# Three long attentions: value buffers set up in the third period, and identity products on TensorE while the pipeline fills

**Trace summary.** One profiled execution on the slowest core, in us unless ns is written; L12 is line 12 of the kernel. 1 busy time (PEld: TensorE's weight loads), 2 busy tenths in 40 slices (PEclk: granted clock), 3 DMA queues, 4 the chain that ended last, 5 costly groups with the idle time before them and its releaser, 6 DMA issues. The chain is left out here.

```text
span 1405.2 us, 43668 instructions
## 1 busy us (share of the span) xinstructions
PE 1193.4 (85%) x15329; PEld 941.9 (67%) x15334; DVE 1102.5 (78%) x2811; ACT 726.8 (52%) x1748; POOL 631.9 (45%) x1044
## 2 busy tenths in 40 slices
PE   2899999997997778969999999869999999615857
PEld 2677777775886666757777777658888888512323
DVE  4788888873997886558888888759999998594976
ACT  1455555553442222225554555447777777486854
POOL 3677777764226661042222223045555555146326
PEclk9999999998999558989999999969999999957977
DMA  8999000000110115410000000000000000010003
GB/s 274 375 343 320 0 0 0 1 3 24 42 41 15 63 70 158 140 35 17 15 11 15 15 15 2 2 23 18 15 15 15 15 15 10 10 55 1 1 16 104
DMA packets 80782, 81.07 MB, mean 58 GB/s; under 512 B 5616, under 2 KB 77040, under 8 KB 80368
## 3 DMA queue, kind: packets, MB, share of 16 engines
q1 hardware_dynamic: 70704, 65.75, 14.4%
q0 software_dynamic: 3072, 8.39, 1.8%
q10 hardware_dynamic: 6912, 5.71, 1.2%
HBM read 31.87 MB, written 47.97 MB: 57 GB/s over the span
## 5 line engine op out<-in xcount | busy, mean ns | idle before, releaser
L498 DVE TENSOR_REDUCE l1x_neg_max<-l1x_scores 128x4 f32<-128x512 f32 x128 | 82.1, 684 | 19.4 <-PE l1x_scores L359 19.4
L498 DVE TENSOR_REDUCE l0a_neg_max<-l0a_scores 128x4 f32<-128x512 f32 x128 | 79.5, 684 | 20.7 <-PE l0a_scores L371 20.6
L807 POOL TENSOR_SCALAR_AFFINE_SELECT l0a_probs_t<-l0a_probs_t 128x512 f32<-128x512 f32 x128 | 95.3, 745 | 0.0
L135 POOL TENSOR_TENSOR l1a_var_eps<-l1a_mean_var,eps 128x1 f32<-128x1 f32 x32 | 6.1, 191 | 191.1 <-DVE l1a_mean_var L129 191.1
L794 POOL TENSOR_TENSOR l0a_by_sin<-l0a_qk,tables 128x256 f32<-128x256 f32 x64 | 57.2, 915 | 76.0 <-DVE l0a_qk L590 76.0
L498 DVE TENSOR_REDUCE l1a_neg_max<-l1a_scores 128x4 f32<-128x512 f32 x128 | 79.3, 681 | 7.2 <-PE l1a_scores L371 7.2
L513 DVE TENSOR_TENSOR l1a_probs_t<-l1a_probs_t,tables 128x512 f32<-128x512 f32 x128 | 82.3, 685 | 0.9 <-ACT l1a_probs_t L664 0.9
L664 ACT ACTIVATE l0a_probs_t<-l0a_scores 128x512 f32<-128x512 f32 x128 | 69.8, 613 | 21.7 <-PE l0a_scores L399 21.7
L664 ACT ACTIVATE l1a_probs_t<-l1a_scores 128x512 f32<-128x512 f32 x128 | 66.1, 603 | 21.7 <-PE l1a_scores L399 21.7
L794 POOL TENSOR_TENSOR l1x_by_sin<-l1x_qk,l_rope 128x256 f32<-128x256 f32 x64 | 45.0, 724 | 59.8 <-ACT l1x_qk L705 59.8
L664 ACT ACTIVATE l1x_probs_t<-l1x_scores 128x512 f32<-128x512 f32 x128 | 66.7, 637 | 1.2 <-PE l1x_scores L399 1.2
(11 more groups left out here) (400 smaller groups left out, 3989.8 us busy)
## 6 DMA issues: line engine op xcount, KB each, us to landing
rows_in<-zeros SPq DMA_DIRECT2D x16, 2048.0 KB, 17.4
l0f_xn<-rows_in SPq DMA_DIRECT2D x39, 128.0 KB, 2.2
rows_out<-l0f_y ACTq DMA_DIRECT2D x39, 128.0 KB, 1.8
l0x_c_t<-in_ctx_t SPq DMA_DIRECT2D x32, 128.0 KB, 2.1
l1x_c_t<-in_ctx_t SPq DMA_DIRECT2D x32, 128.0 KB, 2.1
out<-x_all SPq DMA_DIRECT2D x8, 512.0 KB, 2.9
x_all<-in_x SPq DMA_DIRECT2D x1, 3584.0 KB, 13.1
L_experts_sb<-in_L_experts SPq DMA_DIRECT2D x1, 2048.0 KB, 10.9
```

Of the source, the lines that this page charges most:

```text
L498: dve.tensor_reduce(neg_max[:, g, :], score_banks[g][:].rearrange("p (j s) -> p j s", j=4), axis=AX.X, op=ALU.max, negate=True).then_inc(m ...
L807: pool.affine_select(probs_t[:, g, :, :], probs_t[:, g, :, :], [[0, 4], [1, S]], ALU.is_ge, 0.0, base=0, channel_multiplier=-1).then_inc(z ...
```

**Starting point.**

| what | before |
|---|---|
| median of 3 runs | 1403.44 us |
| the profiled execution's own time | 1406.93 us |
| its span | 1405.2 us |
| its mean granted TensorE clock | 0.912 of full speed |
| TensorE busy (matmul) | 1193.4 us, 85% |
| VectorE busy | 1102.5 us, 78% |
| ScalarE busy | 726.8 us, 52% |
| GpSimd busy | 631.9 us, 45% |

**Computes.**

```python
x = x + _L0_attn_ref(_layernorm(x), ...)                     # l0a: 16 heads of 16, rope, causal
x = x + _L0_xattn_ref(_layernorm(x), ctx_1024, ctx_1024, ...)
x = x + _L0_ffn_ref(_layernorm(x), ...)                      # 8 experts, top 1
x = x + _L1_attn_ref(_layernorm(x), ...)                     # l1a: 16 heads of 16, window of 64
x = x + _L1_xattn_ref(_layernorm(x), ctx_1024, pos, pos, ...)  # l1x: 16 heads, rms norm, rope
x = x + _L1_ffn_ref(_layernorm(x), ...)

# inside each of the three attentions of 16 heads
scores = jnp.einsum('bhsd,bhtd->bhst', q, k) * SCALE
weights = jax.nn.softmax(scores + mask, axis=-1)
out = jnp.einsum('bhst,bhtd->bhsd', weights, v)
```

**Patch.** VectorE: the clearing of the value buffers (and of `neg_max_parts`) becomes a function `values_ready`, called in period 2 instead of period 0: at its very start in l1x (`late`), behind the norm statistics in l0a, and behind `next_norm` in l1a. TensorE: a function `keep_busy(n)` issues n products of the identity with itself (128x128, float32) into the last bank of scores, which no score uses in periods 0 to 3. It is called at the start of period 1 (6 in l0a and l1x, 14 in l1a), at the start of period 2 (4 in each), after `project_v` of period 2 (8 in l0a, 6 in l1x, 4 in l1a), in l0a alone after `turn_qk` of period 2 (4) and after `project_v` of period 3 (6). `rotated` is true in l0a and l1x, `late` in l1x, `x_split` in l0a, `ahead` in l1a and l1x.

```diff
+            def keep_busy(n):
+                for _ in range(n):
+                    pe.matmul(score_banks[HG - 1][:, 0:P], k.ident[:], k.ident[:], start=True, stop=True,
+                              skip_group_check=True)
...
             def body(t, phase, live):
+                filling = isinstance(t, int) and t < SC
+                if filling and t == XN:
+                    keep_busy(6 if rotated else 14)
+                if filling and t == PR:
+                    keep_busy(4)
                 if live(SC):
                     scores(t - SC, (phase - SC) % 2)
...
                 if live(PR):
                     project_v(t - PR, (phase - PR) % 2)
+                if filling and t == PR:
+                    keep_busy(8 if x_split else 6 if late else 4)
+                if filling and t > PR and x_split:
+                    keep_busy(6)
                 if live(PV):
                     project_out(t - PV)
                 if live(PR) and rotated and not late:
                     turn_qk(t - PR)
+                    if filling and t == PR:
+                        keep_busy(4)
...
+            def values_ready():
+                dve.memset(neg_max_parts[:].bitcast(F32), 0.0)
+                dve.memset(v[:], 0.0).then_inc(v_ready, 1)
+                dve.wait_ge(v_ready, 1)
+                dve.memset(v[:, :, :, HD:HD + 1], 1.0).then_inc(v_ready, 1)
+
             def body(t, phase, live):
                 par, xp = phase % 2, (phase - XN) % 2
-                if isinstance(t, int) and t == 0:
-                    dve.memset(neg_max_parts[:].bitcast(F32), 0.0)
-                    dve.memset(v[:], 0.0).then_inc(v_ready, 1)
-                    dve.wait_ge(v_ready, 1)
-                    dve.memset(v[:, :, :, HD:HD + 1], 1.0).then_inc(v_ready, 1)
+                first_values = isinstance(t, int) and t == PR
+                if first_values and late:
+                    values_ready()
...
                     norm_statistics(dve, norm, k, x, t, par)
+                if first_values and not ahead:
+                    values_ready()
...
                 if not rotated:
                     next_norm(t, phase, live)
+                    if first_values:
+                        values_ready()
```

**Effect.** The edit saved 0.56% of the run time.

The changed kernel takes 1397.28 us (median of 6 runs, 1395.77 to 1398.1), the kernel before 1404.84 us (median of 6 runs, 1403.13 to 1408.24). The ratio is 0.9944, 95% interval 0.9932 to 0.9956: about 7.9 us less (0.0056 x 1405), between 6.2 and 9.6 us. The two profiled executions lie further apart than that, 1406.93 and 1397.5 us: the one before is 2.1 us above its kernel's median. So a sum of differences between the two profiles comes out somewhat too large.

A forecast was written before the change was run, and what follows sets the result against it. In the filling periods a chain from norm over projections to first scores was taken to set the time, no engine being full. Terms 2.4 + 1.4 + 0.5 + 2.5 + 1 + 0.5 = 8.3 us, cut to 7: 1396.5 us, range 1393 to 1401.

The forecast's parts named there:

- Whether the gain is over 0.5%: Whole kernel: chance 0.48 of faster by over 0.5%, 0.48 of within 0.5%, 0.04 of slower by over 0.5%.
- The first attention: l0a: clearing off VectorE's start gives 2.4 us; clock kept up through periods 2 to 4 gives 2.5 us.
- in l0a all 2.4 us come off: l0a: clearing costs nothing in period 2, where VectorE idles 2.74 us, so its full 2.4 us is saved.
- The windowed attention: l1a: about 0.5 us from the clearing, as second normalised rows already wait for GpSimd; 0.5 us from the clock.
- GpSimd's reciprocal root: Named for l1x as hidden behind the memset, leaving about 1.4 us; in l1a rows wait 0.53 us for GpSimd behind gathers.
- the 14 products end too early: l1a: the 14 starting products are over well before the first rows come, so the clock gives only 0.5 us.
- The last attention: l1x: about 1.4 us from the clearing, moved into a 4.29 us VectorE idle, and 1 us from the clock.
- Laid into gaps, they should delay nothing.: TensorE: identity products take some 0.13 us each at full clock, twice that at half, in gaps where TensorE waits.
- The way to a slower time: Filling periods: products outrun gaps at half clock, delay transposes while the clock falls, eating the memset's gain: some 1405 us.

**Why the prediction was right, and where its parts were wrong.**

The main cause of the measured outcome is TensorE's clock. While the pipeline of an attention fills, TensorE has gaps, and its granted clock falls to half in them. The identity products in the gaps keep it up: in the first attention it is 1.00 from 25 to 35 us where it was 0.85 and 0.50. With the products alone the kernel takes 1401.13 us against 1405.82 us (ratio 0.9959, 5.8 us less by the ratio, 4.7 us by the medians); with the moved clearing alone 1403.85 us (0.9987, 1.8 us less); with both 1397.28 us (0.9944, 7.9 us less). With products of 8 columns in place of 128 at the same places the time was 1403.25 us (0.9982) and the clock stayed at 0.64 to 0.68 in the first attention, so the work done, and not the mere presence of the instructions, counts. The Trainium skill, in TensorE: Matmul & The Clock Gate, section "What's actually happening", has the slow clock as the default from which activity releases the engine. The traces agree: the first products of the first attention, behind an idle TensorE, take 2.90 us for 12 instructions, and 15 us later 12 of them take 1.50 us.

Point by point:

- **The time.** 1396.5 us was forecast, in a range of 1393 to 1401 us; 1397.28 us was measured. The terms added up to 8.3 us and were cut to 7 us for what other engines take back; 7.9 us came. (The forecast was counted from 1403.44 us, the median of the first three runs before; the median of six is 1404.84 us.) That it came so close is partly luck: by the runs with one half alone the clearing was put too high (4.3 us, against 1.8 us) and the clock too low (4.0 us, against 5.8 us), and these errors nearly cancel. Whether the gain is over 0.5%, on which the forecast put even chances, stays open too (0.56%, interval 0.44 to 0.68%).
- **The first attention, forecast at 2.4 us for the clearing and 2.5 us for the clock, together 4.9 us.** This was right in its mechanism and its size. The first softmax sum came at 47.7 us in place of 53.0 us, 5.3 us earlier, and at 47.6 or 47.7 us in the profiles of three more runs with the moved clearing and full products there. The first normalised rows gave 2.5 us of it. From the transposes of the second sequence's rows until VectorE takes up their projection it was 3.25 us before and 1.85 us after; from the transposes ahead of the first scores to their first maximum 2.87 and 2.13 us. The faster projection of the first sequence (its middle pair took 1.05 us before and 0.62 us after) brings nothing, since the moved clearing keeps VectorE busy until 1.1 us after it is over.
- **The step that failed is to count "in l0a all 2.4 us come off" apart from the clock.** With the moved clearing alone the first normalised rows did come 2.5 us earlier, but only 1.8 us were left at the first softmax sum. TensorE was at half clock from 30 to 40 us, and the first scores, which start there, took 2.09 us instead of 1.68 us, the transposes ahead of them 1.12 us instead of 0.66 us. Beside the products, which hold the clock up, all of it arrives: 50.2 us with the products alone, 47.7 us with both. In the whole kernel the clearing was worth 1.8 us by itself (0.6 to 3.0), where 4.3 us had been forecast, and about 2.1 us on top of the products (0.9959 less 0.9944, times 1405).
- **The windowed attention, forecast at 0.5 us for the clearing and 0.5 us for the clock.** In the profile it passed on 0.3 us (from its first statistics to those of the next attention, 317.5 us before and 317.2 us after), which is less than one profile can show: the stage of experts just ahead of it has the same code in all kernels and took between 143.7 and 146.1 us. I had named GpSimd's reciprocal root as the next wait. It is the gathered row: VectorE waited 1.83 us for it, and 2.89 us in the run with the moved clearing alone. Its gather is issued behind the first root on GpSimd, at 603.23 us before and 597.26 us after, 6.0 us earlier, which is no more than the whole attention had moved; the row is taken up 4.6 us after the first statistics in both. That the 14 products end too early was right: they end 3.9 us before the first transposes, and the first projection still takes 3.62 us at half clock. With none in this attention the kernel took 1398.8 us (ratio 0.9938), by the ratio not to be told from the change.
- **The last attention, forecast at 1.4 us for the clearing and 1.0 us for the clock.** Its filling took 33.1 us before, 31.6 us with the moved clearing alone and 30.0 us with the change. The products outside the first attention, windowed and last together, were worth about 3 us by the ratios, where 1.5 us had been forecast. What I left out is that the clock can fall again behind the last product. Where that fall was short the next scores and the first weighted values took 1.17 and 1.08 us; where it was long, with the very same code there and none in the windowed attention, they took 2.09 and 1.73 us, and the filling 31.7 us.
- **"Laid into gaps, they should delay nothing."** True of the sum, not of each. A product costs 0.25 us at full clock (12 instructions, 6 products, in 1.50 us) and 0.48 us at half, about twice what I gave it. The 6 at the start of the first attention end at 18.06 us, after rows that have stood since 17.06 us. Left out, together with those of the last attention, they changed nothing (1398.06 us, ratio 0.9944), since the next rows and the clearing on VectorE come later anyway.
- **The way to a slower time, products longer than their gaps while the clock falls all the same,** never came about as a whole. In the windowed attention the clock does fall all the same, but the products are over before the rows. In the other two the first 6 end 1.0 us after the first rows, and leaving them out changed nothing.

Open: how the roughly 3 us outside the first attention come about (0.9967 with products in the first attention only, 0.9944 with the change). With products in the first and the last attention and none in the windowed one it was 0.9938, so by the ratios they come from the last attention, but these intervals just touch. What makes the last attention's second fall of the clock short or long, and whether products in the gaps behind the first scores would prevent it, no run has tried. Single profiles don't settle a term of 1 us.

**What to carry to other kernels.**

Where a software pipeline fills or drains, look at TensorE's granted clock and the length of one known product there, not only at what the engines wait for: what a shorter chain brings can be taken back in part by a clock that falls at another point, here 0.7 of 2.5 us. Products without a use in such gaps paid here when they had 128 columns and stood in the gaps between the first steps; a burst that ended 3.9 us before the data arrived brought nothing that could be measured. Look for gaps up to the point where every engine has work: here the last product stood ahead of the first scores, and behind it the clock fell once more. A clearing moved off the start of a chain gives back only up to the next wait, in the windowed attention a gathered row, so look up when that wait's transfer is issued.

**What the hardware showed that I had not expected.**

- The clock rows say 1.00 for the stretch from 15 to 20 us, yet the products there run at half: 12 instructions take 2.90 us, against 1.50 us at 30.26 us, and the transposes that follow them at 17.85 us take 0.63 us for 2, against 0.41 us at 27.9 us. Ahead of the first change of level that a profile records, go by durations.
- A product of 8 columns is hardly cheaper than one of 128 here, with float32 and weights of 128 columns: 12 instructions in 2.70 us against 2.90 us at the start, and 1.51 us against 1.50 us where the clock was up. The load of the weights probably sets the pace (a median of 314 ns for the loads in the first attention, 256 ns for the products themselves); no run varied it. Such products do keep TensorE occupied, but they don't hold the clock: 0.64 to 0.68 from 25 to 40 us, against 1.00.
- Where the clock changes level moves from one execution to the next, and not only between builds. Four runs of one build, with products in the first and last attention, took between 1396.2 us, at a mean granted clock of 0.921, and 1401.36 us, at 0.915. With identical code in the last attention, its filling took 30.0 us in one profile and 31.7 us in another. The same section of the Trainium skill's TensorE: Matmul & The Clock Gate says that the watching of the engine "doesn't reset when your kernel starts"; the runs fit that, though none varied it by itself.
